# Two-stage top-k behind a graph layer: a compact 20-sum table for the first maxima, a later mask, a count guarded on TensorE

## The chip, the cores and the metric

The kernel runs on one core of a Trainium2 chip. The metric is the device time of one execution in microseconds. Before the change it is 462.66 us, the median of 3 runs (462.52 to 462.83).

## The reference

For 3327 nodes with 256 features and a sparse 0/1 adjacency matrix, a graph layer is followed by a layer of product-key experts.

```
mask = (adj > 0);  deg = sum(mask, axis=1)
agg  = mask @ layernorm(x) / max(deg, 1)
x1   = x + relu(concat(self(x), nb(agg)) @ W_comb + b_comb)
sim  = layernorm(x1) @ W_q . keys            # 2 halves x 8 heads x 128 keys
sx, sy = top16(sim[0]), top16(sim[1])        # per head
scores, pk = top16(sx_i + sy_j)              # over the 256 pair sums, pk is the position of the pair
out  = x1 + sum over heads and pairs of softmax(scores) * gelu(x1n . down[pk]) * up[pk]
```

Only pairs with (i+1)(j+1) <= 16 can be among the best 16 sums. There are 50 of them, so only 50 experts can be chosen. By the same argument the best 8 sums are among the pairs with (i+1)(j+1) <= 8, of which there are 20.

## The kernel before, in words

The nodes are cut into T = 26 tiles of 128 rows. Five engines run their own instruction streams, written out by hand and tied by semaphores. A prologue loads and normalises x (f16 high and low parts, `hi` and `lo`), folds weights, and starts tiles 0 to 2. Then `all_tiles` runs `step(i)` on each engine; the work of several tiles is interleaved in a step:

- **TensorE (PE)** in step i: the similarity products of tile i+1 in four groups g (`similar`, L1207, into `sim_ps`), between them `turn` (L1172 and L1174, transposes of the mean over neighbours of tile i+2, which wait for `aggn_ready`), `combine` (L1180 and L1182), `turn_w` and `ascend` (L1223, L1227) of tile i-2, then `descend` (L1214) and `aggregate` of tile i+3 (L1155, L1156: 26 chunks, mask times `lo` and mask times `hi`; column 256 of `hi` is 1, so that column of `agg_ps` counts the neighbours).
- **ScalarE (ACT)** evicts the products (L645), makes the mean from `agg_ps` and `rdeg` (L611), and most of each mask (L601, L607).
- **VectorE (DVE)** in step i: `rank` of tile i+1, four quarters of four rows each (MAX8 on 128 similarities L875, MATCH_REPLACE8 L880, MAX8 L885), `take` of tile i in two halves (`cand` holds the 50 sums of a head: MAX8 L898, MATCH_REPLACE8 L903, MAX8 L908, MATCH_REPLACE8 L913). Inside the last quarter of `rank` stand `count_neighbours` (L853, max(deg, 1) from PSUM, behind the quarter's first four MAX8) and `one_over_count` (L857, its reciprocal, behind the four MATCH_REPLACE8).
- **GpSimd (POOL)** in step i: `fall_top`, `mask_part` (L489) of tile i+4, `pairs` of tile i (L399: seven broadcast additions that fill `cand`; the last signals `cand_ready`, for which `take` waits), `residual` (L452, waits for ACT's relu), and small steps of the second layer norm, of the softmax and of the output. `whole_mask` (L388, L389) makes the masks of tiles 1 to 3 in the prologue.
- **SyncE's DMA queue** loads the next adjacency tile when the mask two tiles before is done.

MAX8 L898 reads `cand[..., 0:TOP8]`: in the order of `RECTS` the last pair that can be among the best 8 is number 41 of 50, so it reads 41 sums. The prologue on DVE also makes `wsim_lo` (L846, `low_of_wsim`), on which PE's first similarity products wait. `last_tile` (L945 to L969) is the tail of the last tile on DVE; PE's `keep_warm` (L1232) issues 22 products there once `drop_ready` of tile 24 has come.

Of the kernel before, what the change touches and what calls it, by code (L numbers as in the profile page):

```python
# [38 lines left out]
P = 128  # L39
# [10 lines left out]
SLOTS = [(i0 + a) * TOPK + b for i0, ni, nj in RECTS for a in range(ni) for b in range(nj)]  # L50
S = len(SLOTS)
assert SLOTS == [i * TOPK + j for i in range(TOPK) for j in range(TOPK) if (i + 1) * (j + 1) <= TOPK]
TOP8 = 1 + max(n for n, s in enumerate(SLOTS) if (s // TOPK + 1) * (s % TOPK + 1) <= 8)


def graph_and_experts(nc, x, adj_t, wself_t, wnb_t, wcomb, bcols, bcomb, wq_t, keys_t, down_t, up, out):
# [13 lines left out]
    with ExitStack() as ctx:  # L70
# [6 lines left out]
        def sem(name):  # L77
            return ctx.enter_context(nc.semaphore(name))
# [33 lines left out]
        raw = sb("raw", [P, 2, T, P], I32)  # L112
        inv = sb("inv", [P, CA, P], BF16)
        mask = sb("mask", [P, 2, T, P], F16)
        deg1 = sb("deg1", [P, 2])
        rdeg = sb("rdeg", [P, 2])
        aggn = sb("aggn", [P, D])
        xs_cur = sb("xs_cur", [P, 2, D])
# [19 lines left out]
        rest = sb("rest", [P, 4, KEYS])  # L138
        s16 = sb("s16", [P, 2, 2, HEADS, TOPK])
        cand = sb("cand", [P, 2, HEADS, S])  # L140

        cvec = cand[0:1].rearrange("p b h s -> p (b h s)")[:, 0:3 * D].rearrange("p (n d) -> p n d", n=3)
        top = sb("top", [P, HEADS, TOPK])
# [61 lines left out]
            [sem(f"{n}_{e}") for e in ("even", "odd")] for n in ("raw_loaded", "xs_loaded", "x_loaded", "stored"))  # L205
        inv_ready, mask_act, mask_rest = sem("inv_ready"), sem("mask_act"), sem("mask_rest")
        first_masks = [sem("first_mask_low"), sem("first_mask_high")]
        agg_done, deg_step, rdeg_ready, aggn_ready = sem("agg_done"), sem("deg_step"), sem("rdeg_ready"), sem("aggn_ready")
        tp_done, lhs_ready, ob_done, r1_ready, x1_ready = (
            sem("tp_done"), sem("lhs_ready"), sem("ob_done"), sem("r1_ready"), sem("x1_ready"))  # L210
        mean_ready, squares_ready, veps_step, rstd_ready, x2_ready = (
# [32 lines left out]
        def _(sp):  # L244
# [79 lines left out]
            load_quarter(1)  # L324
            load_quarter(2)
            load_quarter(3)
            sp.wait_ge(filled, 6)
            load_cur(0, 0)
            load_raw(1, 1)
            load_cur(1, 1)  # L330
# [12 lines left out]
        def _(pool):  # L343
            pool.memset(ident[:], 0.0).then_inc(filled, 1)
            pool.memset(neg_half[:], -0.5).then_inc(filled, 1)
            pool.memset(up_rows[:], 1.0).then_inc(filled, 1)
            pool.memset(hi[:, :, D:D + 2], 1.0).then_inc(filled, 1)
            pool.memset(x_cur[:], 0.0).then_inc(filled, 1)
            pool.memset(ones_row, 1.0).then_inc(filled, 1)
            pool.wait_ge(filled, 6)  # L350
            pool.affine_select(out=ident[:], in_=ident[:], compare_op=ALU.not_equal, fill=1.0, base=0,
                               pattern=[[-1, P]], channel_multiplier=1).then_inc(ident_ready, 1)

# [37 lines left out]
            def pairs(t, b):  # L391

                pool.wait_ge(ranked, 4 * t + 4)
                slot = 0
                for i0, ni, nj in RECTS:
                    o = cand[:, b, :, slot:slot + ni * nj].rearrange("p h (i j) -> p h i j", j=nj)
                    sx = s16[:, b, 0, :, i0:i0 + ni].rearrange("p h (i o) -> p h i o", o=1)
                    sy = s16[:, b, 1, :, 0:nj].rearrange("p h (o j) -> p h o j", o=1)
                    last = pool.tensor_tensor(o, sx.to_broadcast([P, HEADS, ni, nj]),  # L399
                                              sy.to_broadcast([P, HEADS, ni, nj]), ALU.add)  # L400
                    slot += ni * nj
                last.then_inc(cand_ready, 1)

            def fall(t, b):
# [132 lines left out]
            mean_of(0)  # L537
            rstd_of(0)
            whole_mask(2, 0)
            whole_mask(3, 1)  # L540
            residual(1, 1)
            mean_of(1)
            rstd_of(1)
            low_of_x2t(1)
            all_tiles(0, T + 1, step)


# [239 lines left out]
        def _(dve):  # L787
# [62 lines left out]

            def count_neighbours(t, b):
                dve.wait_ge(agg_done, t + 1)
                dve.tensor_scalar(deg1[:, b:b + 1], agg_ps[b][:, D:D + 1], 1.0, None, ALU.max).then_inc(deg_step, 1)  # L853

            def one_over_count(t, b):
                dve.wait_ge(deg_step, t + 1)
                dve.reciprocal(rdeg[:, b:b + 1], deg1[:, b:b + 1]).then_inc(rdeg_ready, 1)  # L857

            count = [0, 0]

# [31 lines left out]
            def take(t, b, sb_, h0, *others):  # L892

                hs = range(h0, h0 + 4)
                best = top if t < T - 1 else last_top
                if h0 == 0:
                    dve.wait_ge(cand_ready, t + 1)
                n = {h: signal(dve.max(best[:, h, 0:8], cand[:, b, h, 0:TOP8]), sb_) for h in hs}  # L898
                if others:
                    others[0]()  # L900
                for h in hs:
                    dve.wait_ge(steps[sb_], n[h])
                    n[h] = signal(dve.match_replace(rem1[:, h], best[:, h, 0:8], cand[:, b, h], TAKEN), sb_)  # L903
                if others:
                    others[1]()
                for h in hs:
                    dve.wait_ge(steps[sb_], n[h])
                    n[h] = signal(dve.max(best[:, h, 8:16], rem1[:, h]), sb_)  # L908
                for h in hs:
                    if h == 0:  # L910
                        at_least(dve, taken_ready, t)
                    dve.wait_ge(steps[sb_], n[h])
                    last = dve.match_replace(rem2[:, h], best[:, h, 8:16], rem1[:, h], TAKEN)  # L913
                    if h < HEADS - 1:
                        signal(last, sb_)
                if h0 + 4 == HEADS:
                    last.then_inc(top_ready, 1)
# [53 lines left out]
            def step(i, b, live):  # L971

                count[b] = 0

                def clear_other():
                    if count[1 - b]:
                        dve.wait_ge(steps[1 - b], count[1 - b])
                        dve.sem_clear(steps[1 - b])
                        count[1 - b] = 0

                if not live(1):
                    clear_other()
                if live(1):
                    rank(i + 1, 1 - b, b, 0, clear_other)
                    if live(-1):
                        rank(i + 1, 1 - b, b, 1, None, lambda: sum_top(i - 1), lambda: one_over_sum(i - 1))
                    else:
                        rank(i + 1, 1 - b, b, 1)
                if i == T - 1:
                    take(i, b, b, 0)  # L990
                    sum_top(i - 1)
                    one_over_sum(i - 1)
                    take(i, b, b, 4)
                    last_tile()
                    return
                if i == T:
                    return
                if live(0):
                    take(i, b, b, 0)
                if live(1):  # L1000
                    rank(i + 1, 1 - b, b, 2)
                if i == T - 2:
                    rank(i + 1, 1 - b, b, 3)
                    take(i, b, b, 4)
                    return
                if live(0):
                    take(i, b, b, 4)
                if live(3):
                    rank(i + 1, 1 - b, b, 3, lambda: count_neighbours(i + 3, 1 - b), lambda: one_over_count(i + 3, 1 - b))
                elif live(1):  # L1010
                    rank(i + 1, 1 - b, b, 3)

# [23 lines left out]
            largest(0)  # L1036
            largest(1)
            count_neighbours(0, 0)
            one_over_count(0, 0)
            largest(2)  # L1040
            largest(3)
            largest(4)
# [6 lines left out]
            low_of_wsim(0, 0)  # L1049
            low_of_wsim(0, 1)  # L1050
            count_neighbours(1, 1)
            one_over_count(1, 1)
            low_of_wsim(1)
            keep_first_x2t()
            rank(0, 0, 1, 0)
# [1 line left out]
            low_of_wsim(3)  # L1057
            rank(0, 0, 1, 1)
            rank(0, 0, 1, 2)
            rank(0, 0, 1, 3, None, lambda: count_neighbours(2, 0), lambda: one_over_count(2, 0))  # L1060
            all_tiles(0, T, step)


        @block.tensor
        def _(pe):
# [81 lines left out]
            def aggregate(t, b, c0, c1):  # L1147

                if c0 == 0:
                    pe.wait_ge(mask_act, t)  # L1150
                    pe.wait_ge(mask_rest, t)
                    at_least(pe, aggn_ready, t - 1)
                for c in range(c0, c1):
                    if c > 0:
                        pe.matmul(agg_ps[b][:, 0:D], mask[:, b, c], lo[:, c], start=False, stop=False)  # L1155
                    mm = pe.matmul(agg_ps[b][:, 0:D + 1], mask[:, b, c], hi[:, c, 0:D + 1], start=(c == 0),  # L1156
                                   stop=(c == T - 1))
                    if c == 0:
                        pe.matmul(agg_ps[b][:, 0:D], mask[:, b, c], lo[:, c], start=False, stop=False)
# [203 lines left out]
```

## Time and profile before

| | us |
|---|---|
| median of 3 runs | 462.66 |
| the profiled execution, its time | 462.9 |
| its span | 461.1 |
| PE busy | 422.4 (92%) |
| DVE busy | 439.0 (95%) |
| ACT busy | 355.1 (77%) |
| POOL busy | 291.4 (63%) |

The span is what the profiler saw from the first to the last instruction. Engines overlap, so busy times don't add. What a busy share is worth depends on which engine the others wait for in each stretch, which the timeline and the waits tell. The rows of a timeline are start, duration, engine, line, operation, output<-input, shapes, and in brackets how long the engine sat idle before it and what ended that. In such a row the duration reaches to the end of the pipelined instruction, and the next one can start sooner; what an instruction costs its engine is the distance between starts.

### The profile page before, as it was taken

What the parts mean: (1) busy time and instruction counts of PE and PEld (TensorE: products, weight loads), DVE (VectorE), ACT (ScalarE), POOL (GpSimd) and SP (SyncE); (2) the same over time, 40 slices, a digit from 0 to 9 for tenths busy, and PEclk for the clock granted to TensorE, in tenths of its full rate; (3) what the DMA queues carried; (4) which work ended last, traced back from release to release, by engine and by line L of the source; (5) the groups of instructions that cost most, each with busy time, mean ns of one, the idle gap of its engine ahead of it and who ended that gap; (6) DMA issues with size and microseconds to landing.
All of it is one profiled execution on the core that took longest, in us unless ns stands there. A gap on an engine that the chain in (4) does not pass through costs nothing.

```text
span 461.1 us, 10893 instructions
## 1 busy us (share of the span) xinstructions
PE 422.4 (92%) x2703; PEld 292.3 (63%) x2703; DVE 439.0 (95%) x3114; ACT 355.1 (77%) x634; POOL 291.4 (63%) x622
## 2 busy tenths in 40 slices
PE   1799899999999999999999999999999999997626
PEld 1588557766776677667766776677667766674215
DVE  5775979999999999999999999999999999999995
ACT  3756448888889888988898889888988898847531
POOL 4656434656865676668657766686577666765553
PEclk9999999999999999999999999999999999999857
DMA  8996801355235523552355235523552360000001
GB/s 283 385 417 230 312 4 44 129 173 173 61 134 184 173 63 133 184 170 72 127 183 181 72 116 184 182 75 112 183 180 76 113 208 24 25 1 12 14 11 35
DMA packets 21069, 62.67 MB, mean 136 GB/s; under 512 B 2395, under 2 KB 16526, under 8 KB 17806
## 3 DMA queue, kind: packets, MB, share of 16 engines
q1 hardware_dynamic: 21006, 61.98, 38.7%
q8 instruction: 21, 0.34, 0.3%
q14 instruction: 42, 0.34, 0.2%
HBM read 55.42 MB, written 3.41 MB: 128 GB/s over the span
## 4 chain that ended last, share of the span: by engine, by line
DVE 37%; PE 24%; POOL 20%; issue 9%; ACT 6%; SPq 2%; DMA 2%; POOLq 0%; ACTq 0%; DVEq 0%
DVE rest L880 9%; DVE s L875 7%; DVE s L885 6%; PE ob_bank L1182 5%; PE sim_ps L1207 5%; POOL cand L399 5%; DVE rem L903 4%; DVE rem L913 4%; DVE top L908 2%; DVE top L898 2%; PE agg_ps L1156 2%; POOL mask L489 2%; PE agg_ps L1155 2%; POOL prob L427 2%; ACT inv L601 2%
## 5 line engine op out<-in xcount | busy, mean ns | idle before, releaser
L1156 PE MATMUL agg_ps<-hi,mask 128*128 128x257 f16 x650 | 146.7, 273 | 0.0
L1155 PE MATMUL agg_ps<-lo,mask 128*128 128x256 f16 x625 | 139.8, 273 | 0.0
L880 DVE MATCH_REPLACE8 rest<-s,sim_sb 128x128 f32<-128x128 f32 x416 | 110.0, 275 | 0.0
L875 DVE MAX8 s<-sim_sb 128x8 f32<-128x128 f32 x416 | 89.3, 276 | 1.0 <-ACT sim_sb L645 1.0
L885 DVE MAX8 s<-rest 128x8 f32<-128x128 f32 x416 | 89.6, 277 | 0.0
L645 ACT ACTIVATE sim_sb<-sim_ps,wsim_scale 128x512 f32<-128x512 f32 x104 | 70.8, 681 | 18.7 <-PE sim_ps L1207 18.7
L1207 PE MATMUL sim_ps<-wsim_hi,x2t_hi 128*128 128x512 f16 x208 | 79.8, 383 | 2.4 <-DVE wsim_lo L846 1.9
L1207 PE MATMUL sim_ps<-wsim_lo,x2t_hi 128*128 128x512 f16 x208 | 79.3, 381 | 0.0
L1156 PEld LDWEIGHTS agg_ps<-hi,mask 128*128 128x128 f16 x650 | 65.2, 100 | 7.7
L1155 PEld LDWEIGHTS agg_ps<-lo,mask 128*128 128x128 f16 x625 | 61.2, 98 | 7.1 <-issue 0.2
L1207 PE MATMUL sim_ps<-wsim_hi,x2t_lo 128*128 128x512 f16 x208 | 62.3, 381 | 0.0
L452 POOL TENSOR_TENSOR x<-r,x_cur 128x256 f32<-128x256 f32 x25 | 19.1, 764 | 67.6 <-ACT r L621 67.6
L399 POOL TENSOR_TENSOR cand<-s 128x64 f32<-128x64 f32 (+5 forms) x182 | 46.8, 295 | 20.7 <-DVE s L885 20.7
L601 ACT ACTIVATE inv<-raw 128x1280 bf16<-128x1280 int32 x44 | 53.2, 1258 | 0.0
L607 ACT ACTIVATE mask<-inv 128x2560 f16<-128x2560 bf16 x22 | 51.7, 2350 | 0.0
L1182 PE MATMUL ob_bank<-wab,lhs 128*128 128x256 f32 x200 | 49.9, 392 | 0.0
L1182 PEld LDWEIGHTS ob_bank<-wab,lhs 128*128 128x128 f32 x200 | 35.9, 189 | 6.9
L1207 PEld LDWEIGHTS sim_ps<-wsim_hi,x2t_hi 128*128 128x128 f16 x208 | 20.4, 98 | 26.5 <-issue 8.9
L913 DVE MATCH_REPLACE8 rem<-top,rem 128x50 f32<-128x50 f32 x200 | 36.6, 194 | 0.2 <-issue 0.2
L903 DVE MATCH_REPLACE8 rem<-top,cand 128x50 f32<-128x50 f32 x200 | 36.6, 194 | 0.0
L1207 PEld LDWEIGHTS sim_ps<-wsim_hi,x2t_lo 128*128 128x128 f16 x208 | 20.3, 98 | 25.0 <-POOL x2t_lo L476 0.7
L880 DVE MATCH_VALUE_LOAD rest<-s,sim_sb 128x8 f32 x416 | 32.8, 79 | 0.0
(158 smaller groups left out, 819.4 us busy)
## 6 DMA issues: line engine op xcount, KB each, us to landing
raw<-in_adj_t SPq DMA_DIRECT2D x25, 1664.0 KB, 7.1
x_cur<-in_x SPq DMA_DIRECT2D x25, 128.0 KB, 6.9
out_x<-out_sb SPq DMA_DIRECT2D x25, 128.0 KB, 6.3
xs_cur<-xs SPq DMA_DIRECT2D x24, 128.0 KB, 7.1
xs<-in_x SPq DMA_DIRECT2D x3, 768.0 KB, 7.4
x<-in_wq_t SPq DMA_DIRECT2D x4, 512.0 KB, 11.0
raw<-in_adj_t SPq DMA_DIRECT2D x2, 832.0 KB, 8.5
x<-in_keys_t SPq DMA_DIRECT2D x4, 256.0 KB, 11.9
```

The lines of the kernel that those rows point to most:

```text
L399: last = pool.tensor_tensor(o, sx.to_broadcast([P, HEADS, ni, nj]), sy.to_broadcast([P, HEADS, ni, nj]), ALU.add)
L601: act.activation(inv[:, r], raw[:, b, r], ACT.Relu, bias=1.0, scale=-1.0).then_inc(inv_ready, 1)
L645: act.activation(sim_sb[:, b, 4 * g:4 * g + 4], sim_ps[g % 2][:], ACT.Copy, scale=wsim_scale[:, 2:3]).then_inc(sim_ready, 1)
L875: done = [signal(dve.max(best[k][:, 0:8], sim_sb[:, b, q]), sb_) for k, q in enumerate(rows)]
L880: done[k] = signal(dve.match_replace(rest[:, k], best[k][:, 0:8], sim_sb[:, b, q], TAKEN), sb_)
L885: last = dve.max(best[k][:, 8:16], rest[:, k])
L903: n[h] = signal(dve.match_replace(rem1[:, h], best[:, h, 0:8], cand[:, b, h], TAKEN), sb_)
L913: last = dve.match_replace(rem2[:, h], best[:, h, 8:16], rem1[:, h], TAKEN)
L1155: pe.matmul(agg_ps[b][:, 0:D], mask[:, b, c], lo[:, c], start=False, stop=False)
L1156: mm = pe.matmul(agg_ps[b][:, 0:D + 1], mask[:, b, c], hi[:, c, 0:D + 1], start=(c == 0), stop=(c == T - 1))
L1182: mm = pe.matmul(ob_ps, lhs4[:, q], wab[:, q], start=False, stop=(q == 3))
L1207: mm = pe.matmul(sim_ps[g % 2][:].rearrange("p a k -> p (a k)"), lhs[:, k], rhs[:, k, g * 512:(g + 1) * 512], start=(n == 0), stop=(n == l ...
```

## The change

The change has four edits. `pairs` adds, behind the seven additions into `cand`, four more into a new table `first` that holds the 20 sums with (i+1)(j+1) <= 8, and `cand_ready` is signalled by the last of the eleven; MAX8 L898 reads the 20 instead of the 41. `whole_mask(3, 1)` moves on POOL from ahead of `residual(1, 1)` to behind `low_of_x2t(1)`. The count of neighbours is no longer put through a maximum with 1 on DVE: TensorE adds 3 times 2^-100 to the count's column by a product of three rows of ones with `tiny`, 128 x 1 in bf16, once per tile behind the first chunk, and DVE takes the reciprocal straight from PSUM, at the place where the maximum stood. One more memset fills `tiny`.

```diff
+FIRST_RECTS = [(0, 1, 8), (1, 1, 4), (2, 2, 2), (4, 4, 1)]
+FIRST = sum(ni * nj for _, ni, nj in FIRST_RECTS)
...
-        deg1 = sb("deg1", [P, 2])
+        tiny = sb("tiny", [3, 1], BF16)
+        first = sb("first", [P, 2, HEADS, FIRST])
...
+            pool.memset(tiny[:], 2.0 ** -100).then_inc(filled, 1)
-            pool.wait_ge(filled, 6)
+            pool.wait_ge(filled, 7)
...
-                slot = 0
-                for i0, ni, nj in RECTS:
-                    o = cand[:, b, :, slot:slot + ni * nj].rearrange("p h (i j) -> p h i j", j=nj)
+                for table, rects in ((cand, RECTS), (first, FIRST_RECTS)):
+                    slot = 0
+                    for i0, ni, nj in rects:
+                        o = table[:, b, :, slot:slot + ni * nj].rearrange("p h (i j) -> p h i j", j=nj)
...
                 last.then_inc(cand_ready, 1)
...
             whole_mask(2, 0)
-            whole_mask(3, 1)
             residual(1, 1)
             mean_of(1)
             rstd_of(1)
             low_of_x2t(1)
+            whole_mask(3, 1)
             all_tiles(0, T + 1, step)
...
             def count_neighbours(t, b):
                 dve.wait_ge(agg_done, t + 1)
-                dve.tensor_scalar(deg1[:, b:b + 1], agg_ps[b][:, D:D + 1], 1.0, None, ALU.max).then_inc(deg_step, 1)
-            def one_over_count(t, b):
-                dve.wait_ge(deg_step, t + 1)
-                dve.reciprocal(rdeg[:, b:b + 1], deg1[:, b:b + 1]).then_inc(rdeg_ready, 1)
+                dve.reciprocal(rdeg[:, b:b + 1], agg_ps[b][:, D:D + 1]).then_inc(rdeg_ready, 1)
...
-                n = {h: signal(dve.max(best[:, h, 0:8], cand[:, b, h, 0:TOP8]), sb_) for h in hs}
+                n = {h: signal(dve.max(best[:, h, 0:8], first[:, b, h]), sb_) for h in hs}
...
-                    rank(i + 1, 1 - b, b, 3, lambda: count_neighbours(i + 3, 1 - b), lambda: one_over_count(i + 3, 1 - b))
+                    rank(i + 1, 1 - b, b, 3, lambda: count_neighbours(i + 3, 1 - b))
...
                     pe.matmul(agg_ps[0][:, 0:D + 1], mask[:, 0, c], hi[:, c, 0:D + 1], start=(c == 0), stop=False)
+                    if c == 0:
+                        pe.wait_ge(filled, 7)
+                        pe.matmul(agg_ps[0][:, D:D + 1], up_rows[:], tiny[:], start=False, stop=False)
...
                 for c in range(c0, c1):
+                    if c == 1:
+                        pe.matmul(agg_ps[b][:, D:D + 1], up_rows[:], tiny[:], start=False, stop=False)
                     if c > 0:
                         pe.matmul(agg_ps[b][:, 0:D], mask[:, b, c], lo[:, c], start=False, stop=False)
```

## Rows read from the trace of the kernel before

**Rows 1.** The page's first part: busy time, share of the span and instructions of each engine.

```profile
PE 422.4 (92%) x2703; PEld 292.3 (63%) x2703; DVE 439.0 (95%) x3114; ACT 355.1 (77%) x634; POOL 291.4 (63%) x622
```

**Rows 2.** One step in steady state: start:end, length, busy time (xinstructions) by engine, PEclk, DMA share.

```profile
202.54:217.86 15.32, 15.11 (x101) 10.36 (x100) 15.32 (x117) 13.40 (x25) 10.43 (x23) 1.00 0.42 141
```

**Rows 3.** PE's timeline in that step and just ahead: start us, us, engine, line, operation.

```profile
199.18 0.38 PE L1207 MATMUL sim_ps<-wsim_hi,x2t_hi 128*128 128x512 f16 x1
...
201.44 0.59 PE L1207 MATMUL sim_ps<-wsim_hi,x2t_lo 128*128 128x512 f16 x2
202.25 0.44 PE L1172 MATMUL tp_ps<-ident,aggn 128*128 128x128 f32 x2 [0.21 <-ACT aggn L611]
...
203.61 0.59 PE L1207 MATMUL sim_ps<-wsim_hi,x2t_lo 128*128 128x512 f16 x2
204.13 0.28 PE L1180 MATMUL ob_bank<-cbias,up_rows 3*128 3x256 bf16 x1
204.34 0.91 PE L1182 MATMUL ob_bank<-wab,lhs 128*128 128x256 f32 x3
```

**Rows 4.** DVE's timeline in the start.

```profile
45.38 3.25 DVE L846 SCALAR_TENSOR_TENSOR wsim_lo<-sim_sb,wsim_scale,wsim_hi 128x1024 f16<-128x1024 f32 x1
...
51.48 2.46 DVE L846 SCALAR_TENSOR_TENSOR wsim_lo<-sim_sb,wsim_scale,wsim_hi 128x1024 f16<-128x1024 f32 x2
...
64.57 0.68 DVE L875 MAX8 s<-sim_sb 128x8 f32<-128x128 f32 x3 [1.01 <-ACT sim_sb L645]
```

**Rows 5.** POOL's timeline: three rows of the start, one of that step, one of the end.

```profile
45.23 2.32 POOL L388 TENSOR_SCALAR mask<-raw 128x2560 f16<-128x2560 int32 x1 [1.55 <-PE agg_ps L1156]
47.52 1.80 POOL L389 TENSOR_SCALAR mask<-raw 128x768 f16<-128x768 int32 x1
...
61.59 0.67 POOL L476 TENSOR_TENSOR x2t_lo<-x2t,x2t_hi 128x256 f16<-128x256 f32 x1 [2.01 <-ACT x2t L640]
...
206.96 0.73 POOL L452 TENSOR_TENSOR x<-r,x_cur 128x256 f32<-128x256 f32 x1 [2.62 <-ACT r L621]
...
445.07 1.79 POOL L399 TENSOR_TENSOR cand<-s 128x128 f32<-128x128 f32 x7 [3.15 <-DVE s L885]
```

**Rows 6.** PE's timeline in the start of the kernel.

```profile
41.48 0.38 PE L1301 MATMUL up_ps<-max,prob 1*128 1x1 f32 x2
...
48.69 0.39 PE L1207 MATMUL sim_ps<-wsim_hi,x2t_hi 128*128 128x512 f16 x1 [1.88 <-DVE wsim_lo L846]
```

**Rows 7.** DVE's groups by form: xcount | busy us, mean ns of one | idle before.

```profile
L875 DVE MAX8 s<-sim_sb 128x8 f32<-128x128 f32 x416 | 89.3, 276 | 1.0 <-ACT sim_sb L645 1.0
...
L898 DVE MAX8 top<-cand 128x8 f32<-128x41 f32 x200 | 23.7, 180 | 0.0
...
L853 DVE TENSOR_SCALAR deg<-agg_ps 128x1 f32<-128x1 f32 x26 | 3.7, 141 | 3.0 <-PE agg_ps L1156 1.9 <-PE agg_ps L1116 1.1
```

**Rows 8.** DVE's timeline at and in the same step.

```profile
200.44 0.13 DVE L853 TENSOR_SCALAR deg<-agg_ps 128x1 f32<-128x1 f32 x1
200.50 0.07 DVE L880 MATCH_VALUE_LOAD rest<-s,sim_sb 128x8 f32 x1
...
201.55 0.14 DVE L857 RECIPROCAL rdeg<-deg 128x1 f32<-128x1 f32 x1
...
207.85 0.45 DVE L898 MAX8 top<-cand 128x8 f32<-128x41 f32 x4
```

**Rows 9.** POOL's groups by form, the sums of the pair table.

```profile
L399 POOL TENSOR_TENSOR cand<-s 128x64 f32<-128x64 f32 x52 | 15.8, 304 | 0.0
...
L399 POOL TENSOR_TENSOR cand<-s 128x32 f32<-128x32 f32 x26 | 6.6, 255 | 0.0
```

**Rows 10.** DVE's timeline in the last tile.

```profile
447.23 0.51 DVE L898 MAX8 last_top<-cand 128x8 f32<-128x41 f32 x4
...
456.00 0.21 DVE L963 TENSOR_TENSOR w<-last_coef,gelu_all 128x50 f32<-128x50 f32 x1 [0.25 <-PE up_ps L1223]
```

**Rows 11.** The page's DMA issues: xcount, KB each, median us from issue to landing.

```profile
raw<-in_adj_t SPq DMA_DIRECT2D x25, 1664.0 KB, 7.1
```

More of the change, by code:

```diff
@@ L52 @@
 assert SLOTS == [i * TOPK + j for i in range(TOPK) for j in range(TOPK) if (i + 1) * (j + 1) <= TOPK]
-TOP8 = 1 + max(n for n, s in enumerate(SLOTS) if (s // TOPK + 1) * (s % TOPK + 1) <= 8)
+FIRST_RECTS = [(0, 1, 8), (1, 1, 4), (2, 2, 2), (4, 4, 1)]
+FIRST = sum(ni * nj for _, ni, nj in FIRST_RECTS)
+assert FIRST == sum((i + 1) * (j + 1) <= 8 for i in range(TOPK) for j in range(TOPK))
 def graph_and_experts(nc, x, adj_t, wself_t, wnb_t, wcomb, bcols, bcomb, wq_t, keys_t, down_t, up, out):
@@ L207, in graph_and_experts @@
         first_masks = [sem("first_mask_low"), sem("first_mask_high")]
-        agg_done, deg_step, rdeg_ready, aggn_ready = sem("agg_done"), sem("deg_step"), sem("rdeg_ready"), sem("aggn_ready")
+        agg_done, rdeg_ready, aggn_ready = sem("agg_done"), sem("rdeg_ready"), sem("aggn_ready")
         tp_done, lhs_ready, ob_done, r1_ready, x1_ready = (
@@ L326, in _ @@
             load_quarter(3)
-            sp.wait_ge(filled, 6)
+            sp.wait_ge(filled, 7)
             load_cur(0, 0)
@@ L393, in pairs @@
                 pool.wait_ge(ranked, 4 * t + 4)
-                slot = 0
-                for i0, ni, nj in RECTS:
-                    o = cand[:, b, :, slot:slot + ni * nj].rearrange("p h (i j) -> p h i j", j=nj)
[L397 to L401, printed above, removed]
+                for table, rects in ((cand, RECTS), (first, FIRST_RECTS)):
+                    slot = 0
+                    for i0, ni, nj in rects:
+                        o = table[:, b, :, slot:slot + ni * nj].rearrange("p h (i j) -> p h i j", j=nj)
+                        sx = s16[:, b, 0, :, i0:i0 + ni].rearrange("p h (i o) -> p h i o", o=1)
+                        sy = s16[:, b, 1, :, 0:nj].rearrange("p h (o j) -> p h o j", o=1)
+                        last = pool.tensor_tensor(o, sx.to_broadcast([P, HEADS, ni, nj]),
+                                                  sy.to_broadcast([P, HEADS, ni, nj]), ALU.add)
+                        slot += ni * nj
                 last.then_inc(cand_ready, 1)
@@ L1038, in _ @@
             count_neighbours(0, 0)
-            one_over_count(0, 0)
             largest(2)
@@ L1051, in _ @@
             count_neighbours(1, 1)
-            one_over_count(1, 1)
             low_of_wsim(1)
@@ L1059, in _ @@
             rank(0, 0, 1, 2)
-            rank(0, 0, 1, 3, None, lambda: count_neighbours(2, 0), lambda: one_over_count(2, 0))
+            rank(0, 0, 1, 3, None, lambda: count_neighbours(2, 0))
             all_tiles(0, T, step)
@@ L1109, in first_hi @@
                     pe.matmul(agg_ps[0][:, 0:D + 1], mask[:, 0, c], hi[:, c, 0:D + 1], start=(c == 0), stop=False)
+                    if c == 0:
+                        pe.wait_ge(filled, 7)
+                        pe.matmul(agg_ps[0][:, D:D + 1], up_rows[:], tiny[:], start=False, stop=False)
             def first_lo(g):
```

1 line of the change is left out of this document (removed).

## The prediction

> **What bounds the kernel now.** The first part of the page puts DVE at 95% of the span and PE at 92% [rows 1], too close to tell by. So I cut one step out of the steady state. It lasts 15.32 us, DVE is busy in all of it, PE for 15.11, ACT and POOL for far less [rows 2]. The waits show the same: DVE waits for nobody in these steps, while PE stands before L1172 for ACT's mean, which waits for DVE's reciprocal L857. In the timeline PE starts the last product of its second group at about 201.44 + 0.22, would be free at 201.87, and starts L1172 at 202.25 [rows 3]. So PE loses 0.38 us per step and could do a step in 15.32 - 0.38 = 14.94. DVE is the bound, with PE only 2.5% behind. A gain on DVE counts in full only up to PE's own length.
>
> In the start the bound is another. DVE's third L846 (1024 elements) takes 3.25 us while POOL makes the mask of tile 3 from 45.23 on; two of the same shape later take 2.46 together, 1.23 each [rows 4, 5]. POOL's second part L389, at 47.52, is stretched to 1.80 likewise. PE idles 1.88 us for that L846 [rows 6], and this goes through to 64.57, where DVE waits 1.01 us for the products of tile 1 [rows 4]. From there on DVE has no gap until the tail.
>
> **The change part by part.** I sum against the profiled execution: span 461.1, its time 462.9. The median of the runs, 462.66, is 0.24 lower; I apply the difference in us to the median.
>
> *Smaller MAX8.* One of 128 elements takes 276 ns and one of 41 takes 180 [rows 7], so 96 / 87 = 1.10 ns per element, and 21 elements fewer save 23 ns. Is the distance between starts cut by as much? MATCH_VALUE_LOAD has 8 elements and costs DVE 0.07 (200.50 to the next instruction by its length, [rows 8]), less than the some 0.10 of the MAX8 minus 0.023, so no floor is seen; bounds 12 and 27 ns. Of 26 tiles x 8, the 12 MAX8 of the last half of tile 24 and of tile 25 are the tail's. 196 x 0.023 = 4.5 us (2.4 to 5.3), all on DVE's path.
>
> *Maximum of the count.* L853 costs 0.06 (200.44 to 200.50, [rows 8]). There are 26 of them [rows 7]; three are in the start, where DVE waits for PE beside them, so 23 x 0.06 = 1.4 us. The reciprocal stays one instruction and moves to L853's place, 1.1 us earlier (201.55 to 200.44). It then reads PSUM. L853 reads the same PSUM column in 0.13 us, L857 its SBUF number in 0.14 [rows 8], so I price that at nothing, with 0.06 per tile, the price of one more whole instruction such as L853, as the other end. The Trainium skill (VectorE: DVE Perf Modes, the section on the TRN2 errata) gives 120 cycles of 0.96 GHz as the fixed part for a PSUM source and 58 for SBUF; by it the reciprocal would cost 0.065 us more and the forecast would be some 1.5 us higher. The row of L853 speaks against it.
>
> What the earlier reciprocal buys: L611 on ACT and L1172 on PE no longer wait for DVE, so PE's 0.38 us comes free. The wait of DVE for `agg_done` stands where it stood; PE leaves the aggregation at 199.18, 1.26 us ahead of DVE's read at 200.44 [rows 3, 8].
>
> DVE's step becomes 15.32 - 8 x 0.023 - 0.06 = 15.08.
>
> *The product with `tiny`.* One per tile on PE, 3 rows of weights, one column; no such row exists. The nearest is L1180: 3 rows, bf16, 256 columns. The group before it is through at 203.61 + 2 x 0.215 = 204.04, L1180 starts at 204.13, L1182 at 204.34 [rows 3]: 0.30 in all, of which 256 columns are 0.11 (two products of 512 columns here span 0.59 and one 0.38, so 512 columns are 0.21). So changing to 3 rows and back costs 0.19 beside the columns. L1301, one row, one column, is two instructions and spans 0.38 [rows 6], so up to 0.3 for one with the gap ahead. If the weights were loaded behind the products before, 0.10 would do. I take 0.20, ends 0.10 and 0.30. PE's step becomes 14.94 + 0.20 = 15.14, which is 0.06 above DVE's 15.08. Over the 21 steps from step 2 to 22 this is 1.3 us, against a lead of PE over DVE of 1.26 at the count; in steps 0 and 1 PE has no `turn_w` and `ascend` to do and builds such a lead. So nearly nothing of it reaches DVE; I put down 0.2 us. In the start two of these products, in the aggregations of tiles 1 and 2, lie on PE's path: 0.4 us. The Trainium skill (TensorE: Matmul & The Clock Gate, Back-to-back issue gap) gives some 60 cycles, 25 ns, for up to 64 columns; by it PE would have no part in this and the time would be 0.5 us lower. The row of L1180 shows that the change of row count costs more than the columns.
>
> *Four more sums on POOL.* 64 elements once and 32 three times: 0.304 + 3 x 0.255 = 1.07 busy [rows 9], 0.9 from start to start as they overlap a little. `cand_ready` comes 0.9 later. In a step POOL idles 2.62 us before L452 at 206.96, waiting for ACT [rows 5], so nothing behind it moves. They start with the step at 202.54 [rows 2] and take 1.79 [rows 5], so they would be done at 205.2, and `take` reads at 207.85 [rows 8]: covered by 2.6 us. In the tail it isn't. POOL's pairs of tile 25 start at 445.07, right when DVE is through with its rank [rows 5], and end at 445.07 + 1.79 + 0.9 = 447.76 instead of 446.86; DVE is ready at 447.23 [rows 10] and now waits 0.6. Eight smaller MAX8 give back 0.18. DVE had 0.25 to spare before w at 456.00 [rows 10], but PE's warm products hang on POOL's `drop`, also behind the pairs, and move by 0.35. I take +0.35 for the tail (0 to 0.8).
>
> *The later mask.* POOL no longer runs L388 and L389 beside the third L846, which then takes 1.23 and ends 2.0 earlier; PE gets its 1.88 back (bounds 1.0 and 1.9, as POOL's residual of tile 1 may now meet the last L846). What is it moved past? On POOL it comes behind L476 (61.59), at some 60.8 after the gain: 2.32 + 0.82, then L489 0.83, then pairs 2.7: done at 67.4. DVE reads the first table two quarters of rank later than it starts the step, 5.3 us (202.54 to 207.85, [rows 2, 8]), from 64.57 - 1.45 = 63.1 on, so at 68.4: 1.0 to spare. MAX8 and MATCH_REPLACE8 run beside L489 in every step without stretching it. On SP the load of raw tile 5 waits for this mask and the two loads of tile 3 stand behind it; they go out at about 64 instead of 49.3 and land, 7.1 us later [rows 11], at 71; PE turns tile 3 in step 1, behind 63.1 + 15. All covered.
>
> **The sum.** Start -1.85 + 0.4, DVE -4.5 - 1.4, PE +0.2, tail +0.35: -6.8 us. 461.1 becomes 454.3, the median 462.66 becomes **455.9**.
>
> **The rivals.**
> A. DVE stays the bound, as summed: 455.9, within 454.3 to 457.2 by the ends of the terms. Chance 0.62.
> B. PE becomes the bound. If `tiny` costs 0.30, PE's step is 15.24, 0.16 above DVE's; 21 x 0.16 - 1.26 = 2.1 us more than A's zero, and 0.2 more in the start: 458.0. For it speaks how near the two engines are [rows 2], against it that L1301's rows are f32. Chance 0.23.
> C. The start's gain is lost: the pairs of tile 0 come after 68.4 because the mask and eleven sums now stand in front of them, or L846 is slow for another reason. Up to 1.5 us: 457.4. Chance 0.05.
> D. The reciprocal from PSUM costs as much more as L853 did, 0.06 [rows 8]: 23 x 0.06 = 1.4 us, 457.3. Chance 0.05. The rule of the Trainium skill named above would do this.
> E. Slower. The column of `agg_ps` that `tiny` adds to has just been written by the product with `hi`, and the array empties before and after. B is 4.7 us faster than before at a price of 0.30; each 0.01 more costs 0.23 us (21 steps and two in the start), so it turns at 0.30 + 4.7 / 23 = 0.50. At 0.7 it would be 462.66 + 0.2 x 23 = 467.3. Two instructions of L1301 together take 0.38 [rows 6], or 0.48 with a gap as ahead of L1180, so 0.5 for one is unlikely. Chance 0.05.
>
> **How the numbers follow.** A change below 0.2% (0.93 us) can't be told from none by such a measurement. A to D all end faster by more; E has 0.02 near the turning point and 0.02 beyond, 0.01 before it. Faster 0.94, same 0.03, slower 0.03. The range takes A's lower end, somewhat lower for a MAX8 saving of 27 ns, and reaches over B, C and D: 454.0 to 458.5.
>
> **What would show it.** MAX8 L898 with 128x20 at some 157 ns; no maximum; the reciprocal in its place at about 141 to 153 ns; a step of 15.1 us with DVE busy throughout; PE without an idle time before L1172, and 0.2 between neighbours around `tiny`; the third L846 at 1.23 us; DVE's first rank of tile 1 at about 63; a wait of DVE for POOL's pairs of 0.6 in the last tile. DVE waiting for ACT's `sim_sb` or for `agg_done` in the steps would show B, L399 as a releaser of DVE in step 0 would show C.

## The result and the profile after

The changed kernel takes 455.74 us, the median of 6 runs (455.2 to 456.1), against 463.06 for the kernel before, 6 runs beside it (462.52 to 464.48). The ratio is 0.9834, with a 95% interval of 0.9816 to 0.9852. The prediction was 455.9. The profiled execution took 456.1, its span is 454.3.

The first part of the page, busy time and share of each engine, against [rows 1]:

```profile
PE 422.1 (93%) x2729; PEld 293.5 (65%) x2729; DVE 430.9 (95%) x3088; ACT 351.1 (77%) x634; POOL 313.1 (69%) x727
```

As before, the shares don't tell what bounds. The first window below is one step by DVE's beat, the second one as long as PE's (its L1184 start 15.10 apart, at 185.34, 200.44 and 215.54; start:end, length, busy time by engine, PEclk, DMA share, GB/s):

```profile
195.76:210.84 15.08, 15.08 (x101) 10.39 (x100) 15.08 (x118) 13.23 (x25) 11.13 (x28) 1.00 0.42 141
196.04:211.14 15.10, 15.10 (x101) 10.41 (x99) 15.10 (x118) 13.25 (x25) 11.15 (x28) 1.00 0.41 141
```

A step is 15.08 instead of 15.32 [rows 2], and now PE is as full as DVE. PE's timeline at the turn and at the new product:

```profile
198.18 0.59 PE L1211 MATMUL sim_ps<-wsim_hi,x2t_lo 128*128 128x512 f16 x2
198.61 0.38 PE L1176 MATMUL tp_ps<-ident,aggn 128*128 128x128 f32 x2
...
205.00 0.27 PE L1163 MATMUL agg_ps<-lo,mask 128*128 128x256 f16 x1
205.20 0.17 PE L1157 MATMUL agg_ps<-tiny,up_rows 3*128 3x1 bf16 x1
205.31 0.28 PE L1159 MATMUL agg_ps<-lo,mask 128*128 128x256 f16 x1
```

L1176 starts 0.43 after the start of two products of 0.215, so with no wait, where before it waited for ACT's mean [rows 3]. From L1163 to L1159 is 0.31, where two neighbours without `tiny` are 0.11 apart (204.89 and 205.00): the product costs PE 0.20, the value that the prediction took.

DVE's timeline at the count and in a take:

```profile
197.12 0.26 DVE L858 RECIPROCAL rdeg<-agg_ps 128x1 f32<-128x1 f32 x1
197.19 0.18 DVE L881 MATCH_VALUE_LOAD rest<-s,sim_sb 128x8 f32 x1
...
204.45 0.50 DVE L899 MAX8 top<-first 128x8 f32<-128x20 f32 x4
204.74 0.20 DVE L904 MATCH_VALUE_LOAD rem<-top,cand 128x8 f32 x1
```

The reciprocal from PSUM costs 0.07 from start to start, as L857 did with its SBUF number (201.55 to 201.62 in the trace before). Durations of this trace mislead here. They are some 0.1 us longer than before in most DVE rows, while the starts lie as far apart as ever. The groups by form show it:

```profile
L876 DVE MAX8 s<-sim_sb 128x8 f32<-128x128 f32 x416 | 99.3, 373 | 1.4 <-ACT sim_sb L650 1.4
L899 DVE MAX8 top<-first 128x8 f32<-128x20 f32 x200 | 24.8, 268 | 0.0
L858 DVE RECIPROCAL rdeg<-agg_ps 128x1 f32<-128x1 f32 x26 | 6.2, 238 | 2.5 <-PE agg_ps L1160 1.4 <-PE agg_ps L1118 1.1
L899 DVE MAX8 last_top<-first 128x8 f32<-128x20 f32 x8 | 0.8, 162 | 0.6 <-POOL first L404 0.6
```

The unchanged MAX8 on 128 elements reads 373 ns instead of 276 [rows 7]. Whoever went by the mean of L899 would find 268 against 180 and call the smaller MAX8 slower. Its rows in the tail, where the records aren't stretched, give 162.

**Where the time went.** Four marks cut the span: S, the start of the last 16 folding products on PE; R, DVE's first MAX8 of tile 1; Q, POOL's first sum of tile 25; and the end. S on PE's timeline after:

```profile
36.97 1.95 PE L1097 MATMUL sim_ps<-x 128*128 128x128 f32 x16
```

The last `wsim_lo` and R on DVE's:

```profile
46.04 1.28 DVE L851 SCALAR_TENSOR_TENSOR wsim_lo<-sim_sb,wsim_scale,wsim_hi 128x1024 f16<-128x1024 f32 x1
...
50.57 2.94 DVE L851 SCALAR_TENSOR_TENSOR wsim_lo<-sim_sb,wsim_scale,wsim_hi 128x1024 f16<-128x1024 f32 x2
...
63.57 0.87 DVE L876 MAX8 s<-sim_sb 128x8 f32<-128x128 f32 x4 [1.08 <-ACT sim_sb L650]
```

POOL's timeline with the moved mask and the first pairs:

```profile
61.23 2.32 POOL L392 TENSOR_SCALAR mask<-raw 128x2560 f16<-128x2560 int32 x1
63.52 0.83 POOL L393 TENSOR_SCALAR mask<-raw 128x768 f16<-128x768 int32 x1
64.31 0.83 POOL L494 TENSOR_SCALAR mask<-raw 128x768 f16<-128x768 int32 x1
65.09 1.81 POOL L404 TENSOR_TENSOR cand<-s 128x128 f32<-128x128 f32 x7
66.86 0.93 POOL L404 TENSOR_TENSOR first<-s 128x64 f32<-128x64 f32 x4
```

The third `wsim_lo` takes 1.28 instead of 3.25 [rows 4]. The mask of tile 3 stands behind `x2t_lo` and the first pairs are ready at 67.8, 0.95 ahead of DVE's first take, whose L899 starts at 68.75. S in the trace before, again on PE's timeline:

```profile
36.34 1.95 PE L1098 MATMUL sim_ps<-x 128*128 128x128 f32 x16
```

| part of the span, us | before | after | difference | predicted |
|---|---|---|---|---|
| up to S | 36.34 | 36.97 | +0.63 | 0 |
| S to R | 28.23 | 26.60 | -1.63 | -1.45 |
| R to Q | 380.50 | 374.61 | -5.89 | -5.9, +0.2 for PE |
| Q to the end | 16.03 | 16.12 | +0.09 | +0.35 |
| span | 461.1 | 454.3 | -6.8 | -6.8 |

Of the edits, the memset of `tiny` and tile 0's product with it stand ahead of S. They are not what moved it: from the start of DVE's first mask to S both traces have 18.12 us (18.22 to 36.34 before, 18.85 to 36.97 after). The chain of waits shows ahead of that mask a DMA of `raw` that it waits for. It took 7.39 us in the trace before and 8.16 in this one:

```profile
10.67 8.16 DMA raw<-in_adj_t
18.85 1.04 DVE mask L802
```

So the changed parts gave 7.43 us, and the medians differ by 7.32. That the two spans differ by just the 6.8 predicted is partly luck.

### The profile page after: what moved, and what is told of

Its sections match the earlier page's. It is cut to its first block, busy times and chain, and to the rows that moved or that the text cites. A ratio compares the mean times of both kernels' runs of the same rounds, so it can differ in the third digit from the quotient of the medians.

```text
span 454.3 us, 11024 instructions
## 1 busy us (share of the span) xinstructions
PE 422.1 (93%) x2729; PEld 293.5 (65%) x2729; DVE 430.9 (95%) x3088; ACT 351.1 (77%) x634; POOL 313.1 (69%) x727
## 4 chain that ended last, share of the span: by engine, by line
DVE 81%; PE 11%; issue 2%; SPq 2%; DMA 2%; POOL 1%; ACT 1%; DVEq 0%; ACTq 0%
DVE rest L881 23%; DVE s L876 17%; DVE s L886 16%; DVE rem L914 8%; DVE rem L904 8%; DVE top L909 4%; DVE top L899 3%; DMA raw<-in_adj_t 2%; PE agg_ps L1236 2%; PE sim_ps L1097 2%; PE sim_ps L1211 1%; PE agg_ps L1159 1%; PE agg_ps L1160 1%; DVE zsum L923 1%; PE agg_ps L1108 1%
## 5 line engine op out<-in xcount | busy, mean ns | idle before, releaser
L1159 PE MATMUL agg_ps<-lo,mask 128*128 128x256 f16 x625 | 140.1, 273 | 0.0
L881 DVE MATCH_REPLACE8 rest<-s,sim_sb 128x128 f32<-128x128 f32 x416 | 120.2, 375 | 0.0
L876 DVE MAX8 s<-sim_sb 128x8 f32<-128x128 f32 x416 | 99.3, 373 | 1.4 <-ACT sim_sb L650 1.4
L886 DVE MAX8 s<-rest 128x8 f32<-128x128 f32 x416 | 100.3, 380 | 0.0
L881 DVE MATCH_VALUE_LOAD rest<-s,sim_sb 128x8 f32 x416 | 74.0, 178 | 0.0
L1159 PEld LDWEIGHTS agg_ps<-lo,mask 128*128 128x128 f16 x625 | 61.1, 98 | 7.2 <-issue 0.2
L914 DVE MATCH_REPLACE8 rem<-top,rem 128x50 f32<-128x50 f32 x200 | 41.5, 291 | 0.0
L904 DVE MATCH_REPLACE8 rem<-top,cand 128x50 f32<-128x50 f32 x200 | 41.4, 290 | 0.0
```

Of the source, the lines that this page charges most:

```text
L876: done = [signal(dve.max(best[k][:, 0:8], sim_sb[:, b, q]), sb_) for k, q in enumerate(rows)]
L881: done[k] = signal(dve.match_replace(rest[:, k], best[k][:, 0:8], sim_sb[:, b, q], TAKEN), sb_)
L886: last = dve.max(best[k][:, 8:16], rest[:, k])
```

## The experiments

All are set against the kernel before, which ran beside them (medians 463.04, 463.22 and 463.89 in the three groups). The kernel after did not run again beside them, so its median stands next to theirs with that much doubt. Since S lies anywhere from 36.13 to 38.91 in these traces, the single edits are read from the parts behind S, and the medians only where they can tell. Where a step's length is given, it is the distance between POOL's first sums of two tiles, unless PE is named.

**The later mask alone** (the kernel before with one edit):

```diff
-            whole_mask(3, 1)
             residual(1, 1)
...
             low_of_x2t(1)
+            whole_mask(3, 1)
```

> The kernel before with only the mask of tile 3 moved behind low_of_x2t(1). Theory (POOL's mask stretches DVE's third L846 and PE waits for it): that L846 takes 1.2 to 1.3 us instead of 3.25, PE no longer waits 1.88, and the time falls by 1.85 us (1.0 to 1.9). Rival (the stretch has another cause, or the mask, now in front of the pairs of tile 0, delays them as much): 0 to 0.3 us.

Measured: 461.7 (ratio 0.9968, 0.9956 to 0.998), 1.3 less. S to R is 26.28, that is 1.95 less than before; R to Q 380.47 and Q to the end 15.92 are as before. The rest is S, at 36.83. The theory holds, with 1.95 for 1.85.

**The compact table alone:**

```diff
+                for table, rects in ((cand, RECTS), (first, FIRST_RECTS)):
...
-                n = {h: signal(dve.max(best[:, h, 0:8], cand[:, b, h, 0:TOP8]), sb_) for h in hs}
+                n = {h: signal(dve.max(best[:, h, 0:8], first[:, b, h]), sb_) for h in hs}
```

> The kernel before with only the table of 20 sums and the MAX8 on it. Theory (DVE's work sets the step): the step falls from 15.32 by 8 x 0.023 to 15.14, in all 4.5 us less on the way to the last tile, 0.3 given back there by the wait for POOL's longer pairs: 4.2 us faster. Rival (PE's wait for the reciprocal sets the step, and that is moved by the other edit): under 1 us, with DVE idle in the steps.

Measured: 459.18 (0.9918, 0.9902 to 0.9933), 3.9 less. Steps are 15.14, R to Q is 376.17, that is 4.33 less than before, for 4.5 predicted. Over the 196 MAX8 on the way that is 22 ns each, for 23. So the slope between two shapes' mean durations gave the right cost to 1 ns, though a duration by itself isn't what an instruction costs.

**The count alone** (`tiny` and the reciprocal from PSUM, the kernel before otherwise):

```diff
+                        pe.matmul(agg_ps[b][:, D:D + 1], up_rows[:], tiny[:], start=False, stop=False)
...
-                dve.tensor_scalar(deg1[:, b:b + 1], agg_ps[b][:, D:D + 1], 1.0, None, ALU.max).then_inc(deg_step, 1)
...
+                dve.reciprocal(rdeg[:, b:b + 1], agg_ps[b][:, D:D + 1]).then_inc(rdeg_ready, 1)
```

> The kernel before with only the count guarded on TensorE and the reciprocal straight from PSUM. Theory (DVE's work sets the step): the step falls by L853's 0.06 to 15.26, 1.4 us less, and two products with tiny on PE's path in the start give 0.4 back: 1.0 us faster. Rival (the freed wait of PE, 0.38 a step less tiny's 0.20, sets the step): 23 x 0.18 = 4.1 us faster.

Measured: 462.21 (0.9985, 0.9971 to 0.9998), 0.8 less. Steps are 15.25 to 15.26. R to Q is 378.95, 1.55 less; S to R is 28.67, 0.44 more. S itself is latest of all here, 38.91: PE's 16 products L1077, ahead of it, took 6.78 us, where the same ones (L1079) took 3.72 in the kernel after, which has the same edit, so it is not the edit's. Why they did is open; the profiled run, 464.53, was the slowest of twelve. PE's wait for the mean is gone here too, and a step is no shorter than DVE's own saving makes it. The rival, by which that wait was the prize, falls. Table and count give 4.33 + 1.55 = 5.88 in the steps, together in the kernel after 5.89. They add up, as savings of one bounding engine do.

**Mask and table, without the count's edit** (the kernel after with the maximum and its wait back on DVE and no `tiny`, the reverse of the diff above):

> The kernel after with the maximum and the wait for it back on VectorE, and no tiny product. Theory (the new count is worth 0.06 us a tile on VectorE, less what the product costs in the start): a step is 15.14 us, PE has 14.94 us of work in it and waits for the count's reciprocal about 0.2 us a tile again ahead of its turn; the time is about 1.0 us above that of the kernel after (456.7). Rival (PE's wait for the count is what the change was worth): a step stays near 15.3 and the time is 3 us or more above.

Measured: 457.1 (0.987, 0.9854 to 0.9886), 1.4 above the kernel after. Steps 15.14, R to Q 376.15, S to R 26.28. PE's timeline at the turn:

```profile
198.53 0.59 PE L1213 MATMUL sim_ps<-wsim_hi,x2t_lo 128*128 128x512 f16 x2
199.17 0.44 PE L1178 MATMUL tp_ps<-ident,aggn 128*128 128x128 f32 x2
```

0.64 from start to start, of which the two products are 0.43: PE waits 0.21, as expected, and it costs nothing. The count's edit is worth 1.54 in the steps and costs 0.32 in the start (26.60 against 26.28, for 0.4 predicted).

**A second product with `tiny` in each tile** (tests how much room PE has):

```diff
+                    if c == 3:
+                        pe.matmul(agg_ps[b][:, D:D + 1], up_rows[:], tiny[:], start=False, stop=False)
```

> The changed kernel with a second product with tiny behind the third chunk of tiles 1 to 25. Theory (in the changed kernel PE needs 15.10 of a step of 15.08 and has about 1.2 us of lead): PE's step becomes 15.30, DVE starts to wait for PE, and the time rises by 21 x 0.2 + 0.4 - 1.2 = 3.4 us. Rival (PE still has room in the step): the 0.4 us of the start alone.

Measured: 460.14 (0.9943, 0.993 to 0.9956), 4.4 above the kernel after, where 3.4 was expected. From the second on the steps are 15.08, 15.08, 15.08, 15.15, then 15.25, and from there on 15.31 on average: the second product cost its 0.20 in full (15.31 against PE's 15.10) and PE is the bound. R to Q is 3.98 longer, S to R 0.43. ACT's eviction of the first group of a tile and DVE's MAX8 that reads it, late in this run:

```profile
290.55 0.69 ACT L650 ACTIVATE sim_sb<-sim_ps,wsim_scale 128x512 f32<-128x512 f32 x1 [0.17 <-PE sim_ps L1213]
```

```profile
291.26 0.87 DVE L876 MAX8 s<-sim_sb 128x8 f32<-128x128 f32 x4
```

DVE starts 0.02 after ACT is through (290.55 + 0.69), so it waits for `sim_sb`, though the record gives no idle time for it. This is the rival B of the prediction, made real: had one `tiny` cost 0.40, the change would have brought 3 us and not 7. The steps of 15.08 last until PE's lead is gone: four steps of 0.23 more than DVE's, and in the fifth 0.06, so about 1.0 us. I had taken 1.26, from the read of `agg_done`; the handover of the first similarity group, shown above, is the tighter one.

**The product over 128 rows instead of 3** (what the 0.20 is made of):

```diff
-        tiny = sb("tiny", [3, 1], BF16)
+        tiny = sb("tiny", [P, 1], BF16)
+        all_ones = sb("all_ones", [P, P], BF16)
...
-                        pe.matmul(agg_ps[b][:, D:D + 1], up_rows[:], tiny[:], start=False, stop=False)
+                        pe.matmul(agg_ps[b][:, D:D + 1], all_ones[:], tiny[:], start=False, stop=False)
```

> The kernel after, with the tiny product taken over 128 rows (weights of ones, 128x128, by a column of tiny numbers) instead of 3. Theory (the 0.20 us of the product is the price of changing the number of rows there and back): the product costs 0.10 to 0.11 us, PE has 15.00 us of work in a step, VectorE bounds as before at 15.08, and the time is 0.1 to 0.4 us below the kernel after, from the start alone. Rival (0.20 us is the price of any further weights and column): PE stays at 15.10, no change of time.

```profile
204.53 0.27 PE L1165 MATMUL agg_ps<-lo,mask 128*128 128x256 f16 x1
204.64 0.17 PE L1159 MATMUL agg_ps<-tiny,all_ones 128*128 128x1 bf16 x1
204.67 0.27 PE L1161 MATMUL agg_ps<-lo,mask 128*128 128x256 f16 x1
```

Between its neighbours lie 0.14 instead of 0.31. A product of one column costs 0.03, less than the 0.10 that I had expected, and 0.17 of the 0.20 were the change to 3 rows and back. The Trainium skill (TensorE: Matmul & The Clock Gate, Back-to-back issue gap) gives some 25 ns for up to 64 columns. This row agrees, and that of the 3-row product doesn't: its price is another. PE's steps, once full, begin at 14.92 and 14.97 and then fall in with DVE's 15.08. S to R is 26.23, 0.37 less. The time, 455.95 (0.9845, 0.983 to 0.9861), doesn't show it against 0.9834 for the kernel after: S was at 37.48 in this trace, and steps bound by DVE don't care what PE has left.

**The compact table first, with a signal of its own** (aims at the wait of 0.6 in the tail):

```diff
-                for table, rects in ((cand, RECTS), (first, FIRST_RECTS)):
+                for table, rects in ((first, FIRST_RECTS), (cand, RECTS)):
...
-                last.then_inc(cand_ready, 1)
+                    last.then_inc(first_ready if table is first else cand_ready, 1)
...
-                    dve.wait_ge(cand_ready, t + 1)
+                    dve.wait_ge(first_ready, t + 1)
```

(and a wait for `cand_ready` ahead of the first MATCH_REPLACE8 of a take).

> The kernel after, with POOL making the compact table ahead of the large one, and a signal of its own for each. Theory (VectorE's first MAX8 of a take waits for the compact table alone, which at the tail comes 1.8 us earlier than before): the 0.6 us wait of the last take falls to 0.2 or less at its first MAX8, part of it may come back at the first MATCH_REPLACE8, which needs the large table; steps stay at 15.08; the time is 0.2 to 0.4 us lower. Rival (the end is set by PE's last products and not by this wait): no change within 0.1 us.

Measured: 455.93 (0.9847, 0.983 to 0.9864), no gain, and in the profiled run the tail is 16.69 for 16.12. The tail of the kernel after, first DVE's timeline:

```profile
440.89 0.42 DVE L899 MAX8 last_top<-first 128x8 f32<-128x20 f32 x4 [0.60 <-POOL first L404]
...
449.33 0.21 DVE L964 TENSOR_TENSOR w<-last_coef,gelu_all 128x50 f32<-128x50 f32 x1
```

PE's:

```profile
441.36 7.51 PE L1236 MATMUL agg_ps<-ident 128*128 128x128 f32 x44 [5.65 <-POOL drop L420]
448.71 0.27 PE L1227 MATMUL up_ps<-ident,w 128*50 128x128 f32 x1
...
449.95 0.29 PE L1227 MATMUL sim_ps<-ident,w 128*50 128x128 f32 x1
```

and POOL's:

```profile
438.18 1.79 POOL L404 TENSOR_TENSOR cand<-s 128x128 f32<-128x128 f32 x7 [3.06 <-DVE s L886]
439.93 0.93 POOL L404 TENSOR_TENSOR first<-s 128x64 f32<-128x64 f32 x4
440.82 0.40 POOL L420 TENSOR_TENSOR drop<-top 128x128 f32<-128x128 f32 x1
...
446.55 0.50 POOL L451 TENSOR_TENSOR w<-coef,gelu_all 128x50 f32<-128x50 f32 x1
```

DVE's timeline in the tail of this experiment:

```profile
440.58 0.42 DVE L899 MAX8 last_top<-first 128x8 f32<-128x20 f32 x4
441.24 0.09 DVE L906 MATCH_VALUE_LOAD rem<-last_top,cand 128x8 f32 x1 [0.23 <-POOL cand L404]
...
442.88 0.09 DVE L916 MATCH_VALUE_LOAD rem<-last_top,rem 128x8 f32 x1 [0.38 <-ACT taken L681]
...
450.08 0.21 DVE L966 TENSOR_TENSOR w<-last_coef,gelu_all 128x50 f32<-128x50 f32 x1 [0.59 <-PE up_ps L1229]
```

and PE's:

```profile
441.71 8.06 PE L1238 MATMUL agg_ps<-ident 128*128 128x128 f32 x44 [5.68 <-POOL drop L420]
449.60 0.27 PE L1229 MATMUL up_ps<-ident,w 128*50 128x128 f32 x1
```

Two things are to be seen. DVE's wait did shrink, from 0.60 to 0.23 at `cand`, but ACT took it back: L916 now waits 0.38 for `taken` and starts 4.37 behind Q, where the same instruction (L914) of the kernel after starts at 4.36. ACT's work hangs on POOL's `drop`, which still stands behind all eleven sums (2.65 behind Q here, 2.64 in the kernel after). Up to w, DVE is ready only 0.17 earlier (10.98 behind Q for 11.15), and there it stood 0.59 and waited for PE. The second thing is that PE's warming products decide: w of tile 24 is ready on POOL at about 447.05, and its turn starts at 448.71, behind them. They start 3.18 behind Q in the kernel after and 3.20 here, but last 7.51 in the one and 8.06 in the other. The windows tell why (PEclk is the last figure but two). Two of the kernel after:

```profile
444.00:446.00 2.00, 2.00 (x12) 2.00 (x11) 2.00 (x22) 0.54 (x1) 1.84 (x3) 0.50 0.00 0
446.00:448.00 2.00, 2.00 (x18) 2.00 (x18) 1.41 (x6) 0.31 (x1) 1.58 (x4) 0.92 0.00 0
```

The second of them in the experiment:

```profile
446.00:448.00 2.00, 2.00 (x12) 2.00 (x12) 1.76 (x10) 0.31 (x1) 1.84 (x4) 0.55 0.00 0
```

PE had idled 5.7 us ahead of the warming products. The granted clock is at its lower level, 1.2 GHz (0.50), as they start, and goes up to 2.4 GHz while they run: in the window from 446 it is 0.92 on average in the kernel after and 0.55 here, so that more of them ran at the lower level. Both kernels with 22 of them and two signals have 8.06, the eight others 6.95 to 7.86; whether the signals delay the rise, no run tells. A second cost is a gap of 0.24 that DVE's record puts down to issue at 99.58, in the third step; with it that step is 15.36, and R to Q is 0.33 longer. The kernel with 128 rows and two signals has the same gap at 99.43. Its cause stays open.

**Product over 128 rows and two signals together:**

> The product over 128 rows and the two signals together. If both theories hold, 0.3 to 0.8 us below the kernel after (455.0 to 455.4), steps at 15.08. If neither, the same as the kernel after.

Measured: 455.9 (0.9842, 0.9822 to 0.9862). S to R 26.24, R to Q 374.91, Q to the end 16.67. The start gains as with 128 rows, while the steps and the tail are those of two signals: the 0.30 that 128 rows alone had in the tail (15.82 for 16.12) is not there, as the warming products took 8.06 again, for 7.00. As a time it is no better than the kernel after, and above the 455.0 to 455.4 expected.

**Three warming products fewer, and three more** (the kernel after otherwise):

```diff
-                    keep_warm(22)
+                    keep_warm(19)
```

> The kernel after with 19 instead of 22 warming products on PE in the tail (0.34 us each, so they end 1.0 us earlier, at 447.7 instead of 448.7). Theory (in the tail PE's own queue of warming products holds the turn of the last tile but one, whose w POOL had ready at 447.05, and through it the last turn): that turn starts 1.0 us earlier, the last turn then waits for VectorE's w (449.57 in the kernel after) instead of for PE, and the time is 0.4 us lower. Rival (VectorE's chain sets the end): no change within 0.1 us. Cost to look for: a lower granted clock in the tail.

> The kernel after with 25 instead of 22 warming products. Theory (they hold the tail): 1.0 us slower, in full. Rival (VectorE's chain sets the end and PE has room): 0.6 us slower or less.

Measured: 455.77 (0.9828, 0.9811 to 0.9845) with 19, 456.28 (0.9839, 0.9822 to 0.9856) with 25. The medians hardly tell, since S was 0.76 earlier in the profiled run with 25. Q to the end does: 15.83 with 19, 16.12 with 22, 17.27 with 25. Three more cost 1.15 in full, as much as the products themselves got longer (8.66 for 7.51), so PE's products, and not DVE's chain, hold the tail. Three fewer bring 0.3, then DVE's w is the last thing that the turn waits for, as this PE timeline shows:

```profile
441.35 6.30 PE L1236 MATMUL agg_ps<-ident 128*128 128x128 f32 x38 [6.26 <-POOL drop L420]
447.49 0.27 PE L1227 MATMUL up_ps<-ident,w 128*50 128x128 f32 x1
...
449.67 0.27 PE L1227 MATMUL sim_ps<-ident,w 128*50 128x128 f32 x1 [0.87 <-DVE w L964]
```

**All three: 128 rows, two signals, 19 warming products.**

> Product over 128 rows, two signals, and 19 warming products. Theory (the two signals gained 0.3 us on VectorE's chain in the tail and PE's warming products took it back): the last w comes 0.3 us earlier after the last step than in warm_19, PE doesn't hold it, and the time is at or up to 0.5 us below that of warm_19, unless the third step's one-off (15.36 instead of 15.07 in both kernels with two signals) takes 0.3 us back. Rival (the two signals are worth nothing by themselves): the same distance from the last step to w as in warm_19.

Measured: 455.81 (0.9834, 0.9812 to 0.9855). Q to the end is 15.70, the shortest of all, and S to R 26.24; R to Q is 0.37 longer, as in the other kernels with two signals. DVE's w starts 11.00 behind Q, for 11.14 with 19 products alone: 0.14 earlier, half of the 0.3 expected, the rest being lost to ACT's `taken` as above. By parts behind S it is 0.4 us shorter than the kernel after, which the medians (455.81 and 455.74) can't show. No version was measurably faster than the change as it stands.

| us | S | S to R | R to Q | Q to the end |
|---|---|---|---|---|
| before | 36.34 | 28.23 | 380.50 | 16.03 |
| mask alone | 36.83 | 26.28 | 380.47 | 15.92 |
| table alone | 36.99 | 28.24 | 376.17 | 16.00 |
| count alone | 38.91 | 28.67 | 378.95 | 16.17 |
| mask and table | 36.81 | 26.28 | 376.15 | 15.86 |
| after | 36.97 | 26.60 | 374.61 | 16.12 |
| second `tiny` | 36.13 | 27.03 | 378.59 | 16.05 |
| 128 rows | 37.48 | 26.23 | 374.67 | 15.82 |
| two signals | 36.96 | 26.61 | 374.94 | 16.69 |
| both | 37.18 | 26.24 | 374.91 | 16.67 |
| 19 warming products | 36.97 | 26.60 | 374.60 | 15.83 |
| 25 warming products | 36.21 | 26.60 | 374.62 | 17.27 |
| all three | 36.98 | 26.24 | 374.98 | 15.70 |

## Why the prediction came out as it did

**DVE bounds, PE just behind.** Right. Steps are 15.08 as worked out, and PE has 15.10. Removing PE's wait alone brought nothing (the count alone, mask and table). Rival A held.

**Smaller MAX8, 4.5 us.** Measured 4.33. The slope held in the distance between starts, with 1.05 ns per element for 1.10.

**Maximum of the count, 1.4 us.** Measured 1.55. The steps account for 1.4 of it. The rest is a single gap that the prediction didn't see when it said that DVE has none from R to the tail. One step is 0.18 longer than its neighbours in the kernel before and in those that keep the maximum (15.50 among 15.32, 15.32 among 15.14); with the count's edit it is 0.07 longer (15.33 among 15.26, 15.14 or 15.15 among 15.08). DVE's row in it, from the trace before:

```profile
148.16 0.20 DVE L913 MATCH_REPLACE8 rem<-top,rem 128x50 f32<-128x50 f32 x1 [0.15 <-issue]
```

Its cause is open. That the steps came out at -5.89 for -5.9 is so in part luck: 0.17 too much for the MAX8 and 0.15 too little for the count cancel. The reciprocal from PSUM costs 0.07 from start to start, so rival D's further 0.06 isn't there, nor the 0.065 estimated from the cycles that the Trainium skill gives (VectorE: DVE Perf Modes, the section on the TRN2 errata).

**`tiny`, 0.20 on PE.** Right in its price and in its reason, the change of row count. PE's step came to 15.10 and not 15.14, because PE's work without `tiny` is 14.90 and not 14.94: I had counted the wait ahead of L1172 alone, but L1174 behind it also came late, 0.27 after it (202.25 to 202.52) for 0.22 in the trace after (198.61 to 198.83). The 0.2 us that I put down for PE didn't come. The lead was overrated, though: with a step 0.23 too long for DVE it lasted some four steps. It didn't matter, as the excess was 0.02 and not 0.06.

**The start, -1.45.** Measured -1.63, of it -1.95 by the mask and +0.32 by `tiny`. The second of the last two `wsim_lo` was in fact stretched beside POOL's work (2.94 for the two instead of 2.46), which the bounds had allowed for; in the kernel with the mask moved alone it was not. It cost nothing that the marks show: with 128 rows it is 2.93 too, and S to R is the shortest. The handover at 68.4 with 1.0 to spare was as worked out, 68.75 and 0.95.

**The tail, +0.35.** Measured +0.09. The wait of 0.6 came as said. The route was right as well: PE's warming products hang on `drop`, and start 3.18 behind Q for 2.89 before, 0.29 later. What was missed is that their own length isn't fixed. They took 7.51 for 7.73 before, and that hid 0.22 of the 0.29. PE's timeline of before at that place:

```profile
447.96 7.73 PE L1232 MATMUL agg_ps<-ident 128*128 128x128 f32 x44 [5.44 <-POOL drop L415]
```

**What no term held** is S, which moved by 0.63 with a DMA. Beyond that the terms gave 0.6 us too little, 0.2 to 0.3 in each of the start, the tail and PE's allowance, and the later S in the profiled run took about as much back.

## What to carry to other kernels

Where two engines are within 3% of each other, take one step's length on each and follow both: a saving counts on the bounding engine up to the other's length, and a wait removed on the other engine brings nothing by itself. Moving work from the bounding engine to the near one pays only while its price stays below the gap that the saving opens; a product here may be one column, but with 3 rows among products of 128 it costs 0.20 us instead of 0.03. When a wait is shortened, look for the next one behind it, as with ACT's `taken` in the tail. And cut the span at marks before judging a few tenths: what happened ahead of the first mark, where these edits change next to nothing, moved these runs by more than some of the edits did.

## What was unexpected of the hardware

- A product of one column costs PE 0.03 us between products of 128 rows if it has 128 rows itself, and 0.20 with 3 rows.
- In the trace after, DVE's recorded durations are 0.1 us longer over most of the run (MATCH_REPLACE8, MAX8 and the rest), with the same distances between starts. The experiment with the two signals, which runs the same code on DVE, has the usual 0.20 for a MATCH_REPLACE8 on 50 elements at 438.73, where the kernel after has 0.30 at 438.29. The mean of MAX8 on 128 elements, 273 to 287 in most traces, is 373 there, 340 and 339 in those with 19 and 25 warming products and 311 in that with all three edits. The cause is open.
- The same 44 warming products took 6.95 to 8.06 us in the ten kernels that have them, by when the granted clock rose from its lower to its upper level: its mean over them is 0.73 where they took 6.95, 0.67 where 7.51, 0.62 where 8.06.
- A short wait can be missing from the record: in the experiment with a second `tiny` DVE reads `sim_sb` 0.02 us after it is written, at 291.26, and its row has no idle time.
